# Holding the attention weights and the masks back until the first tile of x has landed, with fewer warm-up products, in a one-core decoder layer

## The chip, the cores and the metric

The kernel runs on one core of a Trainium2 chip. The metric is device time in microseconds (us); the time of a version is the median of its runs. TensorE (PE) multiplies matrices, VectorE (DVE), ScalarE (ACT) and GpSimd (POOL) work on tiles, SyncE (SP) issues most transfers. Each engine runs its own program in order, and the engines meet through semaphores. DMA issues are instructions of the engine that issues them (here SyncE, and ScalarE for three small ones).

## The reference

x is (32, 64, 256) in float32, the context has the same shape, and 16 heads are used. Three blocks follow one another, each on a layer norm of its input and with a residual:

```
x = x + self_attention(layernorm(x), w_qkv, w_out)      # causal over the first axis (32), heads of 16
x = x + cross_attention(layernorm(x), ctx, segment ids, W_kvc, W_dq, W_uq, W_qr, W_uk, W_kr, W_uv, W_o)
x = x + ternary_feed_forward(layernorm(x), weight, bias)
```

The change lies in the start of the first block, whose core is:

```
qkv = einsum('lne,fe->lnf', x, weight_qkv); q, k, v = split(qkv)
attn = softmax(where(causal, einsum('lnhd,mnhd->nhlm', q * SCALE, k), -inf))
out = einsum('nhlm,mnhd->lnhd', attn, v)
y = einsum('lne,fe->lnf', out, weight_out)
```

## The kernel before

The 2048 rows are 16 tiles of 128 rows. For the self attention tile t holds the 32 positions of 4 columns n, so a tile is read from DRAM through the view `x.rearrange("l (t n) e -> t n l e", n=4)`: 4 groups of 32 rows of 1 KB, rows 64 KB apart. The first phase (`step_a`, i from -2 to 19) is a software pipeline over these tiles; each engine runs its own version of step i, and the order of work inside a step is written out by hand. A second phase (`step_b`) does the cross attention and the feed forward.

In the first phase a tile goes through: load of x (SyncE, `load_x`), statistics (VectorE, L1177 and L1180), variance plus epsilon and the power of -0.5 (GpSimd, L453 and L455), normalised tile xh (VectorE, L1185), its turn by 128x128 blocks (TensorE, L778), the copy xt (ScalarE, L554), keys, queries (TensorE, both L786) and values (L801), four copies of the keys scaled by a mask column into kx (ScalarE, L585, which for tile 0 waits for both masks), copies of queries and values (ScalarE, L571 and L576), scores (TensorE, L822), causal mask (VectorE, L1192), softmax, weighting by the values (L838) and output projection (L849).

TensorE's program begins with products of a tile of ones with itself, written to `quad` and never read; after them it waits for the identity (`in_ident`) and starts the sweep of steps. In step -1 it does keys, queries and values of tile 0 and then the turn of tile 1, in that order; VectorE does the normalised tile 1 and then the statistics of tile 2; in step 0 it begins with the mask of tile 0.

SyncE's queue begins with the loads in the order of the quoted lines; `load_x(t)` waits until the statistics of tile t-2 are made. After the lines shown come wout, seg, kidx, wff and the bias, and then the steps.

```
load_x(0, 0)
load_wqkv(1)
load_wqkv(0)
load_x(1, 1)
load_wqkv(2)
load_x(2, 0)
```

ScalarE issues the identity and the two masks (`parity`, 3 KB, and `causal`, 16 KB), and then has its table loaded and used once (L549). The semaphore `x_in[0]` counts the landed loads of even tiles, 16 for each; `in_masks` counts both masks.

Of the kernel before, what the change touches and what calls it, by code (L numbers as in the profile page):

```python
# [37 lines left out]
def need(eng, sem, count):  # L38

    if count > 0:  # L40
        eng.wait_ge(sem, count)
# [42 lines left out]
def decoder_layer(nc, x, ctx_t, seg, w_qkv_t, w_out_t, w_kvc, w_kvc_t, w_dq, w_uq_t, w_qr,  # L84
                  w_uk_t, w_kr, w_uv_t, w_o, w_ff, b_ff, ident_c, causal_c, parity_c,
                  cos_c, sin_c, sin_q_c, kidx_c, x1_dram, out):
    with ExitStack() as ctx:
# [3 lines left out]
        def sem(name):  # L91
            return ctx.enter_context(nc.semaphore(name))
# [125 lines left out]
        x_in = [sem(f"x_in{p}") for p in range(2)]  # L218
# [94 lines left out]
        def _(eng):  # L313
            def load_x(t, p):

                need(eng, a_stat, t - 1)
                eng.dma_start(xall[:, t, :], x_cols[t]).then_inc(x_in[p], 16)

            def load_wqkv(f):
                eng.dma_start(wqkv[:, :, f * E:(f + 1) * E],  # L320
                              w_qkv_t[:, f * E:(f + 1) * E].rearrange("(k p) f -> p k f", p=P)).then_inc(in_wqkv[f], 16)


            load_x(0, 0)
            load_wqkv(1)
            load_wqkv(0)
            load_x(1, 1)
# [214 lines left out]
        @block.scalar  # L542
        def _(eng):
            eng.dma_start(ident[:, :], ident_c).then_inc(in_ident, 16)
            eng.dma_start(parity[:, :], parity_c).then_inc(in_masks, 16)
            eng.dma_start(causal[:, :], causal_c).then_inc(in_masks, 16)

# [225 lines left out]
        def _(eng):  # L773
# [168 lines left out]


            eng.wait_ge(fills, 1)
            for n in range(20):
                eng.matmul(quad[:, n % 4, 0:P], ones[:, :], ones[:, :], start=True, stop=True)
            eng.wait_ge(in_ident, 16)
            sweep(step_a)
# [516 lines left out]
```

## Time and profile before

| what | value |
|---|---|
| median of 3 runs | 347.32 us (346.38 to 348.71) |
| profiled execution, its own time | 347.17 us |
| its span | 345.3 us |
| its mean granted TensorE clock | 0.989 |
| busy: PE, DVE, ACT, POOL | 317.9, 279.8, 171.7, 174.9 us |

The span runs from the first to the last instruction; the time of the execution has 1.9 us more around it. In the rows below, times are microseconds from the start of the span, and a name such as L778 is a line of the kernel. "xh<-xall" names what is written and what is read. Rows with SPq or ACTq are issues of DMAs by SyncE or ScalarE, with the time that the issue itself took.

### The profile page before, as it was taken

How to read it: one execution, taken by the hardware profiler on the slowest of the kernel's cores; microseconds unless marked ns; L12 is line 12 of the kernel's file. 1: busy time of each engine (PE TensorE's matmuls, PEld its weight loads, DVE VectorE, ACT ScalarE, POOL GpSimd, SP SyncE). 2: the span in 40 equal slices, each digit the busy share in tenths (PEclk: the TensorE clock that was granted, in tenths of full speed). 3: DMA queues.
4: the chain of work that ended last, by engine and by line, in shares of the span. 5: the costliest groups of instructions: out<-in, count | busy, mean ns of one | idle time of the engine just before them, and what ended most of it. 6: DMA issues, size and time to landing. Idle time of an engine off the chain costs nothing.

```text
span 345.3 us, 13316 instructions
## 1 busy us (share of the span) xinstructions
PE 317.9 (92%) x5476; PEld 266.6 (77%) x5476; DVE 279.8 (81%) x581; ACT 171.7 (50%) x391; POOL 174.9 (51%) x224
## 2 busy tenths in 40 slices
PE   8989799998999989899999999999999999999671
PEld 8777587776877468788888888898998898887450
DVE  1499778786866447889989999999999999997954
ACT  1666456564654763446246337436535634733441
POOL 1354354444434064786555565655746656464532
PEclk9999999999999999999999999999999999999995
DMA  4540643534431234444223213123303311320000
GB/s 133 138 106 4 159 133 113 160 118 143 123 93 37 62 84 107 102 93 101 50 71 93 46 50 94 42 55 95 93 6 89 93 35 47 79 63 18 16 18 30
DMA packets 21804, 27.55 MB, mean 80 GB/s; under 512 B 7472, under 2 KB 17264, under 8 KB 21744
## 3 DMA queue, kind: packets, MB, share of 16 engines
q1 hardware_dynamic: 21312, 26.61, 29.4%
q8 instruction: 44, 0.72, 0.8%
q10 hardware_dynamic: 432, 0.09, 0.1%
q14 instruction: 16, 0.13, 0.1%
HBM read 12.53 MB, written 4.19 MB: 48 GB/s over the span
## 4 chain that ended last, share of the span: by engine, by line
PE 62%; DVE 15%; issue 8%; DMA 6%; POOL 4%; ACT 3%; SPq 0%; DVEq 0%; POOLq 0%; ACTq 0%
PE bank L966 15%; PE bank L1044 15%; PE quad L987 8%; DMA xall<-x 5%; PE quad L1017 4%; PE quad L1001 4%; PE bank L786 3%; PE bank L953 3%; DVE xh L1185 2%; PE bank L849 2%; POOL sd L294 2%; DVE rs L1202 2%; PE quad L822 2%; PE bank L778 2%; PE quad L838 1%
## 5 line engine op out<-in xcount | busy, mean ns | idle before, releaser
L301 POOL TENSOR_TENSOR pn<-pe,ri 128x512 f32<-128x512 f32 (+1 forms) x32 | 46.4, 1451 | 51.6 <-DVE ri L1206 51.6
L294 POOL TENSOR_TENSOR sd<-sm,mx 128x512 f32<-128x512 f32 (+1 forms) x32 | 46.5, 1452 | 38.3 <-DVE mx L1198 38.1
L1044 PE MATMUL bank<-wvo,kx 128*128 128x256 f32 x256 | 61.3, 387 | 1.9 <-ACT kx L668 1.6
L1044 PEld LDWEIGHTS bank<-wvo,kx 128*128 128x128 f32 x256 | 46.3, 190 | 8.1 <-ACT kx L668 2.3
L689 ACT ACTIVATE hsq<-late 128x256 f32<-128x256 f32 x16 | 6.7, 417 | 65.3 <-DVE late L1185 65.3
L585 ACT ACTIVATE kx<-bank,parity 128x256 f32<-128x256 f32 x64 | 25.1, 476 | 26.1 <-PE bank L786 26.1
L987 PE MATMUL quad<-kall,qq 64*64 64x64 f32 x2048 | 34.1, 220 | 1.3 <-issue 1.2
L987 PEld LDWEIGHTS quad<-kall,qq 64*64 64x64 f32 x2048 | 31.7, 135 | 3.6 <-issue 1.9
L966 PE MATMUL bank<-qct,wq_latent 96*128 96x128 f32 x256 | 34.0, 276 | 0.0
L786 PE MATMUL bank<-xt,wqkv 128*128 128x128 f32 x256 | 32.8, 281 | 0.5 <-ACT xt L554 0.5
L1202 DVE TENSOR_REDUCE rs<-pe 128x16 f32<-128x512 f32 (+2 forms) x33 | 30.2, 914 | 3.6 <-ACT pe L566 3.4
L786 PEld LDWEIGHTS bank<-xt,wqkv 128*128 128x128 f32 x256 | 29.8, 191 | 3.8 <-issue 2.2
L453 POOL TENSOR_TENSOR ve<-mv,ln_eps 128x1 f32<-128x1 f32 x48 | 11.6, 242 | 40.4 <-DVE mv L1180 40.4
L966 PEld LDWEIGHTS bank<-qct,wq_latent 96*128 96x128 f32 x256 | 31.1, 192 | 0.8 <-issue 0.8
L1198 DVE TENSOR_REDUCE mx<-sm 128x16 f32<-128x512 f32 (+2 forms) x33 | 30.7, 929 | 1.1
L966 PE MATMUL bank<-qct,wq_rope 96*128 96x128 f32 x256 | 31.5, 276 | 0.0
L966 PEld LDWEIGHTS bank<-qct,wq_rope 96*128 96x128 f32 x256 | 29.9, 192 | 1.0 <-ACT qct L663 0.4
L566 ACT ACTIVATE pe<-sd 128x512 f32<-128x512 f32 (+1 forms) x33 | 27.4, 829 | 6.3 <-POOL sd L294 6.3
L455 POOL TENSOR_TENSOR rstd<-ve,neg_half 128x1 f32<-128x1 f32 x48 | 27.1, 564 | 3.8
L1294 DVE TENSOR_TENSOR q_sin<-bank,sin_q 128x512 f32<-128x512 f32 x32 | 22.0, 686 | 3.0 <-PE bank L966 3.0
L1300 DVE TENSOR_TENSOR qq<-qq,q_sw 128x1024 f32<-128x1024 f32 x16 | 20.6, 1286 | 4.5 <-DMA q_sw<-q_sin 4.5
L658 ACT ACTIVATE pt<-quad 128x512 f32<-128x512 f32 x32 | 17.4, 594 | 11.7 <-PE quad L1001 11.6
(125 smaller groups left out, 614.2 us busy)
## 6 DMA issues: line engine op xcount, KB each, us to landing
q_sw<-q_sin SPq DMA_DIRECT2D x64, 128.0 KB, 2.3
xall<-x SPq DMA_DIRECT2D x16, 128.0 KB
x_dram<-x SPq DMA_DIRECT2D x16, 128.0 KB
qq<-w_o SPq DMA_DIRECT2D x4, 512.0 KB, 5.5
xall<-x_dram SPq DMA_DIRECT2D x16, 128.0 KB, 2.4
out<-res SPq DMA_DIRECT2D x16, 128.0 KB, 2.1
kall<-kall SPq DMA_DIRECT2D x8, 128.0 KB, 2.3
wqkv<-w_qkv_t SPq DMA_DIRECT2D x3, 256.0 KB, 5.2
```

Source lines behind the costliest of these rows:

```text
L294: eng.tensor_tensor(heads_in(sd, p, width, half), heads_in(sm, p, width, half), mx[:, p, some, None].to_broadcast([P, some.stop - some.sta ...
L301: eng.tensor_tensor(heads_in(pn, p, width, half), heads_in(pe, p, width, half), ri[:, p, some, None].to_broadcast([P, some.stop - some.sta ...
L455: eng.tensor_tensor(rt[:, p, :], vet[:, p, :], neg_half[:, :], ALU.pow).then_inc(done, 1)
L566: eng.activation(heads_in(pe, p, width, half), heads_in(sd, p, width, half), ACT.Exp, scale=scale).then_inc(done, 1)
L585: final = eng.activation(kx[:, p, :, j, :], a_kp, ACT.Copy, scale=parity[:, 2 + j:3 + j])
L786: final = eng.matmul(dst[:, f, :], wqkv[:, k, (f0 + f) * P:(f0 + f + 1) * P], xt[:, p, k, :], start=k == 0, stop=k == KT - 1)
L966: final = eng.matmul(bank[g][:, h * P:(h + 1) * P], w[:, 4 * g + h, :], qct[:, p, :], start=True, stop=True)
L987: final = eng.matmul(quad[64 * b:64 * b + 64, 2 + s, N * h:N * h + N], qq[rows[s], p, part, h, 64 * b:64 * b + 64], kall[rows[s], s ^ part ...
L1044: final = eng.matmul(b_y, ctxo[:, p, h, :], wvo[:, h, :], start=h == 0, stop=h == HP - 1)
L1198: eng.tensor_reduce(mx[:, p, half_heads(half)], heads_in(sm, p, width, half), AX.X, ALU.max).then_inc(done, 1)
L1202: eng.tensor_reduce(rs[:, p, half_heads(half)], heads_in(pe, p, width, half), AX.X, ALU.add).then_inc(done, 1)
L1294: eng.tensor_tensor(dst.rearrange("p h (b q) -> p (h b) q", b=BPT), src, table[:, None, :].to_broadcast([P, HP, N]), ALU.mult).then_inc(do ...
```

## The change

The change adds one wait to SyncE's queue, behind the load of x's first tile, and the same wait to ScalarE's program, behind the issue of the identity. It takes eight of the twenty products of ones away.

```
             load_x(0, 0)
+            eng.wait_ge(x_in[0], 16)
             load_wqkv(1)
             load_wqkv(0)
             load_x(1, 1)
...
             eng.dma_start(ident[:, :], ident_c).then_inc(in_ident, 16)
+            eng.wait_ge(x_in[0], 16)
             eng.dma_start(parity[:, :], parity_c).then_inc(in_masks, 16)
             eng.dma_start(causal[:, :], causal_c).then_inc(in_masks, 16)
...
             eng.wait_ge(fills, 1)
-            for n in range(20):
+            for n in range(12):
                 eng.matmul(quad[:, n % 4, 0:P], ones[:, :], ones[:, :], start=True, stop=True)
             eng.wait_ge(in_ident, 16)
             sweep(step_a)
```

## Rows read from the trace of the kernel before

**Rows 1.** The page's first part: busy time and share of each engine.

```profile
PE 317.9 (92%) x5476; PEld 266.6 (77%) x5476; DVE 279.8 (81%) x581; ACT 171.7 (50%) x391; POOL 174.9 (51%) x224
```

**Rows 2.** The chain of waits, 0 to 20 us: start, duration, what.

```profile
0.74 5.38 DMA xall<-x
...
8.55 0.42 PE bank L778 x2
...
9.43 1.17 PE bank L786 x8
...
10.63 1.57 ACT kx L585 x4
12.20 0.28 ACT qt L571
...
12.53 0.44 PE bank L778 x2
```

**Rows 3.** The timeline, 0 to 14 us: start, duration, what, [idle before <- releaser].

```profile
0.99 7.37 PE L946 MATMUL quad<-ones 128*128 128x128 f32 x40 [0.99 <-POOL ln_eps L448]
1.14 0.45 ACTq L545 DMA_DIRECT2D parity<-parity_c  x1
1.56 0.93 SPq L320 DMA_DIRECT2D wqkv<-w_qkv_t  x2
1.62 0.65 ACTq L546 DMA_DIRECT2D causal<-causal_c  x1
...
2.53 0.59 SPq L317 DMA_DIRECT2D xall<-x  x1
3.17 0.47 SPq L320 DMA_DIRECT2D wqkv<-w_qkv_t  x1
3.60 0.20 ACT L549 ACTIVATE table_loaded<-ones 128x1 f32<-128x1 f32 x1
...
6.68 0.56 SPq L317 DMA_DIRECT2D xall<-x  x1
...
8.69 0.43 DVE L1177 BATCH_NORM_STATS2 stat<-xall 128x6 f32<-128x256 f32 x1 [0.28 <-DMA xall<-x]
...
10.38 0.41 DVE L1185 TENSOR_SCALAR xh<-xall,mv,rstd 128x256 f32<-128x256 f32 x1 [0.94 <-POOL rstd L455]
...
10.99 0.43 DVE L1177 BATCH_NORM_STATS2 stat<-xall 128x6 f32<-128x256 f32 x1 [0.20 <-DMA xall<-x]
...
11.32 1.03 PE L801 MATMUL bank<-wqkv,xt 128*128 128x256 f32 x4
...
13.74 0.69 DVE L1192 TENSOR_TENSOR sm<-quad,causal 128x512 f32<-128x512 f32 x1 [2.00 <-PE quad L822]
```

**Rows 4.** Line 946 alone, 4 to 5 us, then 6.5 to 7 us: min/median/max ns.

```profile
L946 PE MATMUL quad<-ones x7: 421/421/421, 3.7 to 5.0; 128*128 128x128 f32 x7
...
L946 PE MATMUL quad<-ones x6: 275/275/414, 6.3 to 7.0; 128*128 128x128 f32 x6
```

**Rows 5.** Stretches: busy time, granted clock, DMA share, GB/s.

```profile
2.50:3.00 0.50, 0.50 (x4) 0.50 (x4) 0.00 (x0) 0.50 (x1) 0.00 (x0) 1.00 0.57 35
...
3.50:4.00 0.50, 0.50 (x4) 0.50 (x4) 0.00 (x0) 0.29 (x2) 0.00 (x0) 1.00 1.02 328
...
7.00:7.50 0.50, 0.50 (x7) 0.50 (x6) 0.00 (x0) 0.00 (x0) 0.29 (x2) 1.00 0.28 98
```

**Rows 6.** DMA issues: KB each, median us from issue to landing.

```profile
wqkv<-w_qkv_t SPq DMA_DIRECT2D x3, 256.0 KB, 5.2
...
wff<-w_ff SPq DMA_DIRECT2D x1, 256.0 KB, 3.2
...
causal<-causal_c ACTq DMA_DIRECT2D x1, 16.0 KB, 5.1
```

**Rows 7.** The page's queue row of instruction fetches, and the chain at 39.6 us.

```profile
q8 instruction: 44, 0.72, 0.8%
...
39.61 1.88 issue
```

More of the change, by code:

```diff
@@ L324, in _ @@
             load_x(0, 0)
+            eng.wait_ge(x_in[0], 16)
             load_wqkv(1)
@@ L544, in _ @@
             eng.dma_start(ident[:, :], ident_c).then_inc(in_ident, 16)
+            eng.wait_ge(x_in[0], 16)
             eng.dma_start(parity[:, :], parity_c).then_inc(in_masks, 16)
@@ L944, in _ @@
             eng.wait_ge(fills, 1)
-            for n in range(20):
+            for n in range(12):
                 eng.matmul(quad[:, n % 4, 0:P], ones[:, :], ones[:, :], start=True, stop=True)
```

## Prediction

> **What bounds the kernel now.** I read the page's first part, then the chain of waits, then the timeline of the first 14 us, then the stretches of that time. TensorE is busy for 92% of the span, VectorE for 81% [rows 1], but these averages hide what matters here: the change touches only the first microseconds, and there nothing computes before data arrives. In the chain [rows 2] the reader is to see that the first link is the load of the first x tile: issued at 0.74 us, landed 5.38 us later, at 6.12. From there it is one serial path: statistics and reciprocal root (to 8.4), the turn of tile 0 at 8.55, its keys at 9.43, the four scaled copies into kx at 10.63, the copy of the queries at 12.20, then the turn of tile 1 at 12.53. The turn of tile 1 is the gate through which every later tile follows, each step waiting for results of the step before. So a shift of that gate is a shift of the end, unless something later moves too; the sum below is made for that one time, 12.53.
>
> **The products of ones.** They are 40 records (two a product) from 0.99 to 8.36 [rows 3]. Early ones take 421 ns and start 0.21 us apart (seven from 3.7 to 5.0); after 6.5 they take 275 ns [rows 4]. This is TensorE at its level of 1.2 GHz, then at 2.4; the granted clock reads 1.00 in both stretches [rows 5], so the durations tell the level. Now they end just before the turn of tile 0 could start (8.55), so they cost nothing. Twelve products are 24 records: the first at 1.0, the rest from about 1.4 in steps of 0.21, the last starting at 6.1 and ending near 6.5. With x landed earlier, twenty would hold the turn until 8.4; twelve don't. Removing eight products is worth nothing by itself, it only clears the way. Its cover against a cost is that the engine has reached its upper level by then, which this execution shows to happen between 6.3 and 6.5, at the very end of the twelve.
>
> **When x0 lands (T).** Today the load has the first two weight loads (issued from 1.56) and the masks (1.14 and 1.62) beside it [rows 3]. Bounds: as now, 5.38 us after issue; or as x2, issued at 6.68, whose statistics were released at 10.99, 4.3 us [rows 3]. That gives T between 5.0 and 6.1. For little gain speaks that the weights' bytes come only from about 3.1: the DMA moves 35 GB/s in 2.5 to 3.0 and 328 in 3.5 to 4.0 [rows 5]. For a gain speaks that x0 then still had 3 us to go. A peculiar stretch tells how x loads run: around 7.0 to 7.5, the DMA share is 0.28 at 98 GB/s [rows 5], about four and a half engines of 16, while x1 and the value weights are outstanding. I read it as four engines that carry the x tiles whole and so finish last. The Trainium skill, "DMA: Bandwidth & Descriptors", section on why a DMA increments its semaphore by 16, says that a DMA is spread over the largest number of engines, up to 16, that divides the outermost sizes of both sides; x's side starts with a dimension of 4, so the page gives four engines, and by that rule the trace's 0.28 agrees. I take T = 5.4, a little nearer to the x2 row than to the present.
>
> **The weights, now behind a wait.** SyncE is held at the wait until T; queued behind it are all its loads. By the present issue times [rows 3] they leave at T for the keys' weights, T+0.5 queries' weights, T+1.0 x1, T+1.6 values' weights, T+2.2 x2, then wout and the small ones. The keys' weights: a 256 KB load took 3.2 us (wff) at best, 5.2 for the three of wqkv [rows 6]; keys of tile 0 want them at T+3.3 (9.43 less 6.12). With the DMA otherwise empty I take 3.2: hidden by 0.1 us. At 5.2 they would cost 1.9 there, 1.0 of it eaten by an early x. The queries' weights at T+0.5+3.2, perhaps 0.8 later behind the first (256 KB at 328 GB/s [rows 5]): T+4.5 against a need at T+4.2; kx is being copied meanwhile for 1.57 us, which hides it. The values' weights are needed at T+5.2 (11.32 less 6.12) and are the last in line: their quarter on x's four engines, 64 KB at 98 GB/s, is 0.65 us behind x1's T+4.6 of the next part, so T+5.3; with 1.03 us of work they end at T+6.4, hidden too, since tile 1 is later still (below).
>
> **x1, the term that decides.** It was issued at 2.53 and its statistics were released at 8.69, 6.1 us; xh of it is complete at 10.79, which is 2.1 later [rows 3], ready 1.7 us before the gate. Now it is issued at T+1.0. By bytes: first bytes of the weights at T+1.5 (1.56 to about 3.1 now); the quarter of 512 KB that lies on x's four engines is 128 KB, at 98 GB/s 1.35 us; x1 itself 1.35; some 0.4 to be signalled: T+4.6. By the x2 row T+1.0+4.3 = T+5.3, by its own row T+7.1. I take T+4.9, between the bytes and x2's row, as nothing is left over from an x tile before it. The gate then opens at T+4.9+2.1+0.1 = T+7.1, which is 12.5 with T = 5.4, against 12.53. The Trainium skill, same page, "Rules for kernel authors", says to issue a DMA early and wait late so that its fixed cost overlaps; this change does the reverse, the fixed cost of four loads now comes after x0's. By that rule one would expect a loss, which is the second rival below; the trace bears out the fixed part (about 1.5 us from issue to bytes).
>
> **Masks and ScalarE.** The two masks leave at T and T+0.5. The causal one took 5.1 us [rows 6], beside everything else; 3 us if undisturbed would be my guess from the 256 KB row. kx needs both: its first copy could start at T+4.5, and kx plus queries' copy (1.9 us) must be done by T+7.1, so masks up to T+5.2 cost nothing; at T+5.6 they cost 0.4. I take zero. Behind the wait on ScalarE sits its table load: from the first mask's issue to the end of the table's first use is 2.66 us (1.14 to 3.80) [rows 3]; the turned tile needs ScalarE at T+2.87. Hidden by 0.2 us; if not, a few tenths.
>
> **The rest of SyncE's queue.** x2 leaves at T+2.2 = 7.6 instead of 6.68 and lands by its row at 11.9, at worst (6.1) 13.7. VectorE takes its statistics ahead of the mask of tile 0 at 13.74 [rows 3], needing 0.6 us: hidden by 1.2, at worst late by 0.6. wout, seg, wff move by 0.9 and are wanted only from tile 0's output projection on. GpSimd's queue isn't touched; it issues none of the moved loads.
>
> **Instruction stream.** Eight products fewer are 32 fewer TensorE instructions. Instructions are fetched in 44 pieces of 16 KB [rows 7] (10952 weight loads and matmuls, some 250 a piece), so every later boundary falls elsewhere in the steps. One wait named issue, at 39.61 for 1.88 us inside a burst of small matmuls [rows 7], may be such a fetch come late. It can vanish (minus 1.9), or another can appear (plus 1.9). I take zero.
>
> **Sum.** Gate at 12.5 against 12.53: 0.0, against the profiled execution's own 347.17 us (span 345.3, 1.9 around it); the median shown is 347.32, 0.15 above. Forecast 347.2. Bounds: T from 5.0 to 6.1 and x1 from T+4.6 to T+7.1 give a gate from 11.8 to 15.4, minus 0.7 to plus 2.9; the upper end would need both worst rows at once, and I take it as 1.8.
>
> **Rivals.**
> 1. x0 gains its full 1.1 us and x1 follows at the byte rate: gate near 11.8, 346.5. For it: the empty DMA. Against it: it needs masks and table load hidden too. Chance 0.17.
> 2. Slower: the wait for x0 is replaced by one for x1. Place: VectorE's second statistics, ahead of the gate. Price: 1 us for each us that x1 lands after 10.4, the point from which it decides. With x0 still at about 5.9 (its slowness its own) and x1 5.0 us after issue: 11.9, plus 1.5, 348.7. Chance 0.20.
> 3. TensorE is not at 2.4 GHz for tile 0, because the products end sooner and it then stands for a microsecond. Keys and queries (2.05 us) and values (1.03) take about twice as long, up to plus 3 less what waits hide, with the next tile's keys after them plus 3 in all: 350.2. Against it: the level rose before the twelve would end. Chance 0.12.
> 4. A fetch wait vanishes, 345.3, or appears, 349.1: 0.07 each.
> The forecast itself (within 0.6 us): 0.37.
>
> **How the numbers follow.** The range 345.3 to 349.5 holds the forecast and all but the clock case and tails. About 1% (3.5 us) is what a measurement of this kernel can tell from no change; only the clock case with something added reaches it above, nothing but two gains together below: faster 0.04, same 0.87, slower 0.09.
>
> **What the changed profile would show.** x0's wait on VectorE ends at 5.0 to 5.9 instead of 6.12; the products end near 6.5; keys of tile 0 before 9.2; statistics of x1 released by its DMA at 10.0 to 10.9; the turn of tile 1 at 12.0 to 13.2, released by VectorE's xh and no longer by the queries' copy; tile 0's matmuls at 275 ns (421 would be the third rival); the wait at 39.61 there or not. I am wrong if the end moves by more than the gate does, or if masks or weights release the keys' copy.

## The result and the profile after

The changed kernel takes 349.19 us (median of 20 runs) beside 347.27 us of the kernel before on the same chip: ratio 1.0063, 95% interval 1.0042 to 1.0085, so about 2.2 us slower, clear of noise though under 1%. The profiled execution took 348.55 us, its span 346.6. All ratios, here and below, leave out executions more than 1.5% above the fastest of their kernel (one of them, of the wide products with the count kept, took 521 us), while the mean clocks count every execution.

The timeline of the changed kernel, 0 to 15 us (start, duration, what, idle before and its releaser; line numbers are one or two higher than before), answers to [rows 3]:

```profile
0.99 4.75 PE L948 MATMUL quad<-ones 128*128 128x128 f32 x24 [0.99 <-POOL ln_eps L449]
4.87 0.93 SPq L320 DMA_DIRECT2D wqkv<-w_qkv_t  x2
...
4.95 0.43 DVE L1179 BATCH_NORM_STATS2 stat<-xall 128x6 f32<-128x256 f32 x1 [4.95 <-DMA xall<-x]
...
5.84 0.59 SPq L317 DMA_DIRECT2D xall<-x  x1
...
7.06 0.20 ACT L551 ACTIVATE table_loaded<-ones 128x1 f32<-128x1 f32 x1
...
7.28 0.41 PE L780 MATMUL bank<-ident,xh 128*128 128x128 f32 x2 [1.53 <-DVE xh L1187]
...
8.16 3.68 PE L788 MATMUL bank<-xt,wqkv 128*128 128x128 f32 x16 [0.47 <-ACT xt L556]
...
10.24 1.57 ACT L587 ACTIVATE kx<-bank,parity 128x256 f32<-128x256 f32 x4 [2.13 <-PE bank L788]
11.13 0.43 DVE L1179 BATCH_NORM_STATS2 stat<-xall 128x6 f32<-128x256 f32 x1 [4.00 <-DMA xall<-x]
...
11.68 1.13 PE L803 MATMUL bank<-wqkv,xt 128*128 128x256 f32 x4
...
12.83 0.41 DVE L1187 TENSOR_SCALAR xh<-xall,mv,rstd 128x256 f32<-128x256 f32 x1 [0.94 <-POOL rstd L456]
...
13.34 0.41 PE L780 MATMUL bank<-ident,xh 128*128 128x128 f32 x2 [0.54 <-issue]
...
14.53 0.69 DVE L1194 TENSOR_TENSOR sm<-quad,causal 128x512 f32<-128x512 f32 x1 [0.26 <-PE quad L824]
```

From its chain of waits the load of x0, and from the timeline of the kernel before its keys and queries:

```profile
0.74 4.11 DMA xall<-x
```

```profile
9.43 2.05 PE L786 MATMUL bank<-xt,wqkv 128*128 128x128 f32 x16 [0.47 <-ACT xt L554]
```

The reader is to see four things. x0 lands 1.3 us earlier (0.74 + 4.11 = 4.85 against 6.12). The turn of tile 0 follows at 7.28, again 1.3 earlier. From there the gain melts: keys and queries take 3.68 us where they took 2.05, and x1, issued at 5.84 and no longer at 2.53, lands only at 11.1. The turn of tile 1, the gate, stands at 13.34 against 12.53 [rows 2]: 0.8 us late. The last thing it needs is xh of tile 1, complete at 13.24 (12.83 + 0.41); values of tile 0 end at 12.81.

The stretches of the same execution (busy of PE, PEld, DVE, ACT, POOL, then granted clock, DMA share, GB/s) tell why keys and queries were slow:

```profile
6.00:7.00 1.00, 0.00 (x0) 0.00 (x0) 0.28 (x1) 1.00 (x1) 0.60 (x2) 1.00 0.71 208
...
8.00:9.00 1.00, 0.84 (x4) 0.84 (x5) 0.00 (x0) 0.11 (x1) 0.00 (x0) 0.61 0.55 158
9.00:10.00 1.00, 1.00 (x7) 1.00 (x6) 0.00 (x0) 0.00 (x0) 0.00 (x0) 0.50 0.71 246
...
12.00:13.00 1.00, 0.81 (x4) 0.38 (x2) 0.17 (x1) 0.42 (x2) 0.71 (x2) 1.00 0.59 169
```

Before, the clock reads 1.00 in every microsecond up to 22, as in this one:

```profile
10.00:11.00 1.00, 1.00 (x12) 1.00 (x11) 0.42 (x2) 0.37 (x1) 0.34 (x1) 1.00 0.97 277
```

The products tell when TensorE reached 2.4 GHz: from 4.8 us on they take 275 ns and no longer 421. Line 948 alone, 5 to 5.5 us (min/median/max ns):

```profile
L948 PE MATMUL quad<-ones x7: 275/275/294, 4.8 to 5.5; 128*128 128x128 f32 x7
```

TensorE then stood idle from 5.74 to 7.28, did the short turn, stood again until 8.16, and fell to 1.2 GHz (granted 0.50) from about 8.2 to 11.6.

The waits called issue at the end of the first phase, from the chain of waits, 85 to 110 us, of the changed kernel:

```profile
91.88 1.91 issue
...
94.88 2.38 issue
...
98.34 1.61 issue
...
101.04 2.40 issue
...
104.52 1.21 issue
```

Before they were 1.33, 2.38, 1.30, 2.40 and 1.20 us; they grew by 0.9 in sum, and the wait at 39.61 [rows 7] is gone. From the first mask to the last of the 16 tiles the first phase takes 89.74 us (14.53 to 104.27) against 89.94 (13.74 to 103.68). So most of the gate's shift survives (0.6 of 0.8 us), and the instruction stream adds nothing to it here. The other 0.7 us by which this span is longer come in the second phase, where I did not trace them.

### The profile page after: what moved, and what is told of

Same layout as the page of the kernel before. It is cut to its first block, busy times and chain, and to the rows that moved or that the text cites. A ratio compares the mean times of both kernels' runs of the same rounds, so it can differ in the third digit from the quotient of the medians.

```text
span 346.6 us, 13284 instructions
## 1 busy us (share of the span) xinstructions
PE 318.2 (92%) x5460; PEld 266.3 (77%) x5460; DVE 279.7 (81%) x581; ACT 171.8 (50%) x391; POOL 174.8 (50%) x224
## 3 DMA queue, kind: packets, MB, share of 16 engines
HBM read 12.53 MB, written 4.19 MB: 48 GB/s over the span
## 4 chain that ended last, share of the span: by engine, by line
PE 55%; DVE 19%; DMA 9%; issue 9%; POOL 5%; ACT 3%; SPq 1%; DVEq 0%; POOLq 0%; ACTq 0%
PE bank L1046 14%; PE bank L968 13%; PE quad L989 7%; DMA xall<-x 6%; PE quad L1019 4%; PE quad L1003 4%; PE bank L788 3%; PE bank L955 2%; DVE xh L1187 2%; DVE rs L1204 2%; POOL sd L294 2%; PE quad L824 2%; DVE qq L1296 1%; POOL pn L301 1%; DVE pt L1213 1%
## 5 line engine op out<-in xcount | busy, mean ns | idle before, releaser
L788 PE MATMUL bank<-xt,wqkv 128*128 128x128 f32 x256 | 34.5, 290 | 0.5 <-ACT xt L556 0.5
L788 PEld LDWEIGHTS bank<-xt,wqkv 128*128 128x128 f32 x256 | 31.4, 200 | 3.8 <-issue 2.6
L454 POOL TENSOR_TENSOR ve<-mv,ln_eps 128x1 f32<-128x1 f32 x48 | 11.6, 242 | 43.2 <-DVE mv L1182 43.2
```

The source lines that it names most:

```text
L788: final = eng.matmul(dst[:, f, :], wqkv[:, k, (f0 + f) * P:(f0 + f + 1) * P], xt[:, p, k, :], start=k == 0, stop=k == KT - 1)
```

## The experiments

Every run has its ratio to the kernel before, taken beside it on the same chip (5 rounds). The mean granted clock over all timed executions is given where it matters: a stretch of L us at 0.50 lowers it by L/2 over the span, 0.001 is 0.35 us. For the kernel before it was between 0.9854 and 0.9871 in the series of the experiments (0.9868 in the first). This mean is not of the start alone: every profile has 8 to 10 us at 0.50 at its end, and some have another stretch of 3.4 us at 0.50 (near 43, 146 or 322 us). A lower mean says that clock was lost, and only the stretches of a profile say where.

### The parts of the change

**Twelve products alone.**

```
-            for n in range(20):
+            for n in range(12):
```

> Only the twelve products, no waits. In the kernel before, the products end at 8.36 and the turn of tile 0 starts at 8.55. Theory X (the loss comes from x1 landing late behind the wait, and TensorE's idle time): without the waits x0 lands near 6.1 as before and x1 near 8.7; TensorE stands from about 5.7 or 6.5 to 8.5, up to 2.8 us. If idle time drops its level, keys of tile 0 run at granted clock 0.50 and the turn of tile 1 comes up to 1.7 us late, ratio 1.002 to 1.005; if the level holds, ratio 1.000 within 0.002. Rival Y (the loss is a shift of instruction fetches by 32 instructions): the whole loss of the change shows here, ratio 1.004 to 1.008, with granted clock 1.00.

Measured: 1.0064 (1.0037 to 1.0091), mean clock 0.9793. As much as the whole change loses, with no wait added. Its profile: x0 lands where it did, TensorE idles from 6.2 to 8.6, and keys and queries of tile 0 run at half clock. Two of its stretches:

```profile
7.00:8.00 1.00, 0.00 (x0) 0.00 (x0) 0.01 (x1) 0.00 (x0) 0.75 (x2) 1.00 0.27 97
...
10.00:11.00 1.00, 1.00 (x7) 1.00 (x6) 0.41 (x1) 0.00 (x0) 0.48 (x1) 0.50 0.87 254
```

And its chain of waits:

```profile
9.47 3.54 PE bank L786 x16
13.01 0.86 PE bank L801 x4
13.87 0.22 PE bank L778 x2
```

The gate is near 13.8 (the chain has 13.87, the timeline 13.71), later than with the whole change, and the last mask comes 1.7 us later than before (105.36 against 103.68). Both the level and the instruction count could be the cause, which a later group tells apart.

**Both waits, twenty products.** The two `wait_ge` lines of the change, nothing else.

> Both waits, twenty products. Theory X1 (x1's landing decides): x0 lands at 4.9, the turn of tile 0 waits for the products (near 7.3 to 8.4), x1 lands at 11.1, turn of tile 1 near 13.3 as after the change, ratio to before 1.003 to 1.008. Rival X2 (TensorE's level of 1.2 GHz decides): with products up to the turn of tile 0 the clock stays 1.00 and the ratio falls to 0.998 to 1.002.

Measured: 1.0022 (0.9987 to 1.0058), mean clock 0.9856, granted 1.00 in the profile's first 18 us. A third of the loss by the ratio, though this interval and the change's overlap, and the gate all the same at 13.35. Its chain of waits goes through the values' weights and not through the clock:

```profile
0.74 4.27 DMA xall<-x
...
6.64 5.21 DMA wqkv<-w_qkv_t
...
11.90 1.13 PE bank L803 x4
...
13.35 0.41 PE bank L780 x2
```

The values end at 13.03 and xh of tile 1 at 13.24, so both late transfers meet at the same gate, x1 last by 0.2 us. The gate of the changed kernel's profile (13.34) is therefore that of x1: the half clock before it cost nothing at this gate.

**Only SyncE's wait, twelve products** (the weights and x1 are held, the masks are not).

> Twelve products, wait only on SyncE (weights and x1), masks issued at once. Theory X1: all of the loss is here, x0 at 4.9 to 5.2, x1 near 11, turn of tile 1 near 13.3, ratio 1.004 to 1.008. Rival (masks): the masks' share is missing and the ratio is 1.000 to 1.003.

Measured: 1.0029 (1.0000 to 1.0059), mean clock 0.9854. Gate at 13.34. The masks held nothing up in any run (the copy into kx is released by the keys); I had expected 1.004 or more here, and the ratio came out just inside the band of the masks' rival. What it lacks to the change's is 1.2 us, of which its higher mean clock can make up to 1.0; in its profile the granted clock is 1.00 in tile 0, after 1.02 us of idle time.

**Only ScalarE's wait, twelve products.**

> Twelve products, wait only on ScalarE (masks). x0 lands near 6.0 with the weights beside it; the masks land near 9 and the first copy into kx starts at 10.6 as before or up to 0.5 later. Theory X1: ratio within 0.002 of that of the twelve products alone. Rival (masks): ratio 1.004 or more.

Measured: 1.0040 (1.0008 to 1.0073), mean clock 0.9799. As the twelve products alone, within the intervals: x0 at 5.7, clock 0.50 from 10 to 13.3 us.

### TensorE's level or its instruction count

**Twelve products and eight small ones, no waits.**

```
-            for n in range(20):
+            for n in range(12):
                 eng.matmul(quad[:, n % 4, 0:P], ones[:, :], ones[:, :], start=True, stop=True)
+            for n in range(8):
+                eng.matmul(quad[0:32, n % 4, 0:32], ones[:, 0:32], ones[:, 0:32], start=True, stop=True)
```

> No waits; twelve full products and then eight of 32 by 32, so the instruction count of TensorE is that of the kernel before, and the products end near 6.5 instead of 8.4. Theory C (the loss of the twelve comes from TensorE's level falling to 1.2 GHz in its idle time): granted clock 0.50 in keys of tile 0 in the profile or in most executions, ratio 1.004 to 1.009 as for the twelve alone. Rival F (it comes from 32 instructions fewer, which move the instruction fetches): ratio 0.998 to 1.002, and the wait near 39.6 is back.

Measured: 1.0022 (0.9996 to 1.0048), mean clock 0.9827: between the bands. The profile has the clock at 0.50 for over six microseconds and all three projections at half speed, from the chain of waits:

```profile
9.61 3.78 PE bank L786 x16
13.39 1.71 PE bank L801 x4
```

Its first mask is at 16.25, 2.5 us late. The clock thus falls with the count restored. The ratio is 0.0042 under that of the twelve alone, with a mean clock higher by 0.0034: the clock can make 1.2 of these 1.5 us, and the count is not excluded by this run alone.

**Twelve products of 256 columns, no waits** (the tile of ones is 256 wide and `0:2 * P` its columns).

> No waits; twelve products of 256 columns: instruction count of the changed kernel (32 fewer), TensorE busy until near 8. Theory C: granted clock 1.00 throughout, ratio 0.996 to 1.001 (the wait near 39.6 gone, little else). Rival F: ratio 1.004 to 1.009 as for the twelve alone.

Measured: 1.0037 (1.0015 to 1.0059), mean clock 0.9861. The level is held, and it is slower all the same. I first read this as the price of 32 instructions fewer.

**The same with eight small products behind**, so that the count is that of before.

> No waits; twelve wide products and eight of 32 by 32, so the count of TensorE's instructions is that of the kernel before and its level is held. If the 0.37% of the twelve wide ones belongs to the count: 0.998 to 1.002. If it belongs to the wide products: 1.002 to 1.005.

Measured: 1.0055 (1.0026 to 1.0084). The count is not the cause of this loss: with it restored the wide products are as slow or slower. In both profiles they end late (9.0 us, and 9.0 with the small ones) and put the turn of tile 0 at 8.86 to 8.9 instead of 8.55; that explains 0.3 us, the rest of their 1.3 stays open.

**The change with the count restored** (eight small products behind its twelve).

> The change with eight products of 32 by 32 behind its twelve, so that TensorE has the instruction count of the kernel before. If the fetches make about half of the change's loss: ratio 1.002 to 1.004, with the waits near 92, 98 and 104 us back at 1.3, 1.3 and 1.2 us and that near 40 us back. If the fetches are no part of it: 1.005 to 1.008, as the change.

Measured: 1.0054 (1.0024 to 1.0085), mean clock 0.983. Nothing comes back beyond noise. The issue waits went back to 1.33, 1.30, 1.20, and the one at 40.44 (1.60 us) returned, as expected, and the two cancel. Its profiled execution (347.27 us, its fastest) is of interest for the level: TensorE stood idle for 1.46 us, nearly as long as in the changed kernel's, and kept 2.4 GHz. From the timeline:

```profile
7.59 0.41 PE L780 MATMUL bank<-ident,xh 128*128 128x128 f32 x2 [1.46 <-DVE xh L1189]
...
8.47 2.05 PE L788 MATMUL bank<-xt,wqkv 128*128 128x128 f32 x16 [0.47 <-ACT xt L556]
```

The gate is at 13.37 all the same.

**The change with its twelve products wide.**

> The change with its twelve products 256 columns wide, so that TensorE is busy until near 8, with the count of the change. If the level makes part of the change's loss: granted clock 1.00 in keys of tile 0, mean clock as before, ratio 1.003 to 1.005. If the level hides behind the late gate: first mask at 14.5 all the same and ratio 1.005 to 1.008.

Measured: 1.0026 (0.9997 to 1.0056), mean clock 0.9876, clock 1.00 in tile 0, gate at 13.03. Holding the level takes 0.0037 off the change's ratio; the two intervals overlap a little.

**32 instructions more, no waits:** sixteen full and twelve small products.

> No waits; sixteen full products and twelve of 32 by 32: 32 TensorE instructions more than before, the products ending near 8. Theory F (fetch boundaries matter): the pieces of 16 KB fall elsewhere, and the ratio leaves 1.000 by 0.003 or more one way or the other, with other issue waits in the chain after 30 us. Rival (only the number of busy products matters, by TensorE's level): ratio 0.998 to 1.002 and the same issue waits as before.

Measured: 0.9960 (0.9931 to 0.9988). The count does matter in this direction. The first phase takes 88.17 us from first to last mask (13.42 to 101.59) instead of 89.94, and the four kernels with 32 more have 86.4 to 88.2 against 88.4 to 91.3 of the eight with the count of before, that kernel among them. Its issue waits in the chain:

```profile
90.24 1.19 issue
...
92.52 2.36 issue
...
95.96 1.19 issue
...
98.23 2.39 issue
...
101.71 1.34 issue
```

In sum they are 8.5 us, against 8.6 before and 9.5 in the changed kernel, and none over 1.1 us is left near 40 us, where before had 1.88: this kernel has the better side of both. A step has some 225 TensorE instructions (789 recorded matmuls in the seven steps from 40 to 81 us, each with a weight load) and a fetched piece about 250, so that a boundary seems to stay near one place of the step; that a fetch is what such a wait waits for is inferred, no row names it.

### The order and the spread of the loads

**x1 ahead of SyncE's wait, twelve products.**

```
             load_x(0, 0)
+            load_x(1, 1)
             eng.wait_ge(x_in[0], 16)
             load_wqkv(1)
             load_wqkv(0)
-            load_x(1, 1)
```

> The changed kernel with x1 loaded ahead of SyncE's wait, its weights still behind. Theory X1 (x1 behind the wait opens the gate late): x1 lands near 8 instead of 11.1, the turn of tile 1 near 12.0 to 12.5, released by queries or values, first mask near 13.5 instead of 14.5; the ratio is 0.003 below that of the change, 1.002 to 1.005 with the level low, which twelve products leave. Rival: the weights, now last, hold the values; first mask stays at 14.5 and the ratio at 1.006.

Measured: 1.0009 (0.9985 to 1.0033), mean clock 0.9846. The timeline shows x1's statistics at 7.25 in place of 11.13:

```profile
5.07 1.44 SPq L320 DMA_DIRECT2D wqkv<-w_qkv_t  x3
...
5.15 0.43 DVE L1179 BATCH_NORM_STATS2 stat<-xall 128x6 f32<-128x256 f32 x1 [5.15 <-DMA xall<-x]
...
7.25 0.42 DVE L1179 BATCH_NORM_STATS2 stat<-xall 128x6 f32<-128x256 f32 x1
...
11.10 1.84 PE L803 MATMUL bank<-wqkv,xt 128*128 128x256 f32 x4
```

What is left is the level: the values take 1.84 us instead of 1.03, gate at 12.77. It was lost here after only 1.22 us of idle time.

**The same with twenty products.**

> As the last one with twenty products. Theories C and X1 together: clock 1.00, first mask at 12.7 to 13.4, ratio 0.997 to 1.000. If F holds, no different from the last one beyond 0.002.

Measured: 0.9983 (0.9960 to 1.0006), mean clock 0.9875; gate at 11.70, released by the queries' copy, first mask 12.92. With both causes gone the loss is gone, and the gate is 0.8 us ahead of before; a gain in the time is not clear of noise.

**The order alone:** x0, x1, then the weights, no waits.

> The kernel before with x1 loaded ahead of the weights, no waits, twenty products. Theory X1 (x1 behind the weights is never needed early, what counts is when x0, then x1, then the values' weights land): x0 near 6, the keys' weights later than before because x1 goes ahead of them on the same engines, first mask 13.5 to 14.5, ratio 1.000 to 1.003; the gain seen with x1 first behind a wait then belongs to x0 landing at 5.0. Rival (the order alone makes that gain): ratio 0.997 to 0.999.

Measured: 0.9984 (0.9955 to 1.0012), first mask 13.16; the gate 11.94, x0's statistics at 5.64. That x0 lands earlier by the order is not shown: in kernels with no wait on SyncE and the order of before its statistics start anywhere from 5.73 to 6.26. The ratio is that of order and waits together (0.9983), and neither is clear of 1.

**x laid out tile by tile in DRAM, nothing else changed.**

```
-        x_cols = x.rearrange("l (t n) e -> t n l e", n=NPT)
+        x_cols = x
-        "x": lay(x),
+        "x": lay(np.asarray(x).reshape(L, NT, NPT, E).transpose(1, 2, 0, 3).reshape(NT, P, E)),
```

> The kernel before with x laid out tile by tile in DRAM (the host hands it over in that order, as it does with the other inputs), so that a tile's load has 128 rows in its outermost dimension. Theory S (an x tile rides on four DMA engines only): the DMA share is 1 and not 0.28 while x tiles are moved, x0 lands near 3.5 to 4.5 and x1 before 6, later x loads take 3 us or less in place of 5 to 6, ratio 0.985 to 0.995. Rival: x tiles are slow for another reason, landing times and ratio as before within 0.002.

Measured: 0.9925 (0.9891 to 0.9960). x0 lands at 3.1 us. A stretch of its trace:

```profile
2.50:3.00 0.50, 0.50 (x4) 0.50 (x4) 0.00 (x0) 0.50 (x1) 0.00 (x0) 1.00 1.11 298
```

And the timeline:

```profile
3.16 0.43 DVE L1177 BATCH_NORM_STATS2 stat<-xall 128x6 f32<-128x256 f32 x1 [3.16 <-DMA xall<-x]
```

The DMA share is 1.11 where it was 0.57 [rows 5] before, and from 2.5 to 7 us it stays at 0.9 or above, where before it had fallen to 0.28 [rows 5]. VectorE's whole wait for x loads falls from 7.4 us to 3.8. So the x tile had been riding on about a quarter of the engines. The layout also puts the rows of a tile side by side instead of 64 KB apart, and no run separates the two; but 98 GB/s at a share of 0.28 is 22 GB/s for a busy engine and 328 at 1.02 is 20 [rows 5], so the engines that moved x were few and not slow. Not all of the gain is at the start: the first mask is 1.6 us earlier (12.19), and the first phase is 1.6 us shorter (88.37 us), with no issue wait near 40 us left although the count is that of before.

**The change with the same layout.**

> The changed kernel with the same layout of x. If the loss of the change came from x1 queueing on four engines, the change is now worth nothing or gains: x0 near 3.3, x1 near 8, and the ratio is that of the layout alone within 0.002; the twelve products still leave TensorE idle, so the level may be low. If the reversed order itself costs (issue to bytes 1.5 us twice), the ratio is 0.002 to 0.006 above that of the layout alone.

Measured: 0.9908 (0.9875 to 0.9940), first mask 11.32 against 12.19 of the layout alone. With x quick, no cost of the change is seen. Two things go with that. The mean clock was 0.9900 here and 0.9859 for the layout alone, up to 1.4 us, so a small cost may be hidden. And x0 lands so early (2.9 us) that the twelve products last up to the first turn (6.15, without idle time before it), and the clock stays at 1.00 in tile 0; twenty products hold that turn until 7.03. The earlier first mask is not kept: the last comes at 100.50 against 100.56.

**Layout and 32 instructions more.**

> No waits, x laid out tile by tile, sixteen full products and twelve small (32 instructions more). If the two gains add: ratio 0.988 to 0.990 (0.9925 times 0.996). If one gain takes the other's place: 0.992 to 0.994.

Measured: 0.9857 (0.9816 to 0.9897), from six executions, one of them left out: by the median the fastest kernel of this study. Its first phase is 86.35 us long (12.21 to 98.56).

**The same with both waits.**

> As the last one with both waits of the change. With x on all DMA engines the waits cost or give at most 0.002: ratio within 0.002 of the last one's. If holding the weights back is a gain once x is quick (first mask 11.3 against 12.2), 0.002 to 0.003 below it.

Measured: 0.9912 (0.9881 to 0.9943), mean clock 0.9815, 0.9840 without the waits. 0.005 above its neighbour, against both expectations; the profiles differ by 0.3 us at the first mask. The clock can make 0.9 of the 1.9 us. Why the waits take the rest is not settled; part may be the few executions of the neighbour.

**x1 ahead of the wait and 32 instructions more, in x's own layout.**

> The change with x1 loaded ahead of SyncE's wait, sixteen full products and twelve small. If the gains add (0.9983 with twenty products, 0.996 for 32 instructions more): 0.993 to 0.996, first mask near 13, first phase 88 us from first to last mask instead of 90. If not: 0.997 to 1.000.

Measured: 0.9930 (0.9905 to 0.9954). The two gains add, within the interval (0.9983 times 0.996 is 0.9943); it beats both kernels without touching the layout. The profile doesn't show the first mask near 13 that I expected but one at 14.11, x0 having landed at 6.22 us; it is of the slowest of 13 executions (347.98 us, median 344.92). The first phase is 88.05 us long, as expected.

## Why the prediction was wrong

The range held the median (349.19 in 345.3 to 349.5), and so did "within 1%". The forecast of no movement did not hold: the kernel moved by 1.0063, clear of its interval. A measurement of this kernel tells less than the 1% that I allowed it: the interval is 0.2% to either side. And one of my own signs of being wrong came true: the gate moved by 0.8 us, the profiled span by 1.3 and the time by 2.2.

**The products of ones: the step that failed.** I wrote that the removal is worth nothing by itself and that its cover is the upper level, reached between 6.3 and 6.5 and so at the very end of the twelve. It was reached, by 4.8 us already, and then lost: the twelve products end at 5.74 (I had 6.5), the engine stands for 1.5 us, and 1.2 GHz comes back at about 8.2; tile 0's keys and queries take 421 ns each, my own sign of the third rival. The same number alone, without waits, costs 2.2 us (1.0064). By the mean clock (0.9868 in the next series less 0.9825) the change lost 0.0043 of the span or 1.5 us at most; putting the eight products back took 1.4 us off (1.0063 less 1.0022), making its products wide 1.3 (less 1.0026), each in another series and with intervals that overlap a little. This was the third rival, and it was given 0.12 because I asked whether the level would be reached and not whether it would be kept. The Trainium skill, "TensorE: Matmul & The Clock Gate", section "Why this matters for your kernels", advises against long idle gaps of TensorE between bursts of matmuls, as they make throughput drop. The pauses here (1.5 and 0.5 us around the short turn) are shorter than those it names, and the level fell all the same; here the measurement decides. In other profiles it outlasted 1.46 us of idle time: removing products costs nothing for certain only if the rest run up to the first turn.

**x1 and the values' weights: mis-sized.** The term was T+4.9; measured 11.1 less 4.85, T+6.3. The load took 5.3 us from issue, between the rows of 4.3 and 6.1 that bounded it, and far from the bytes' 3.6: in 8.00 to 8.50 us the DMA moved only 68 GB/s. The values' weights behind it came at T+6.8 (11.85 less 5.01, in the run with both waits and twenty products) instead of T+5.3. T itself was 4.85 and not 5.4, under my lower bound of 5.0. The gate came 0.8 us late instead of 0.0. The second rival named this mechanism; both waits with twenty products measure it at 1.0022, 0.8 us. In the profiled execution of the change the two delays run in parallel up to the one gate, and x1's alone sets it: 13.34 with the clock at 0.50, 13.35 and 13.37 in the two runs with the clock at 1.00. The prices don't simply add: 0.0064 for the twelve products alone and 0.0022 for the waits alone, 0.0063 together; with x0 earlier TensorE's idle time is shorter, 1.5 us against 2.4. With the level held the change's ratio falls to 1.0022 or 1.0026, which suggests that the low level costs time in other executions than the profiled one; no kept trace shows where. The same twelve products with the masks not held stand at 1.0029. Holding the masks had no price beside the twelve products alone (1.0040 and 1.0064), so I put that down to executions that kept the level, which is argued and not shown. The 0.4 us that I added for the signal of the landing is shown by no run either.

**Right.** That x0 would land earlier (by 1.3 us), that x rides on four engines' worth of DMA, that keys' and queries' weights are hidden (the keys started on xt at 8.16), that masks and table load are hidden (table used at 7.06, xt wanted ScalarE at 7.72), and that a shift of the gate reaches the end of the first phase (0.6 of 0.8 us).

**The instruction stream: zero, by two things that cancel.** The wait at 39.61 vanished, as one of the fourth rivals said, and the later ones grew. Restoring the count in the change gave nothing beyond noise (1.0063 and 1.0054). That 32 more would gain 0.4% no step of mine had.

**Not settled.** How the loss divides between the level and x1 in the changed kernel, beyond the estimate above; why the level fell in some executions and not in others with the same idle time; the wide products' remaining 1.0 us; the loss of the waits in the last layout run; and what exactly an issue wait waits for.

## What to carry to other kernels

Let warm-up matmuls reach to the first real work; taking a few away cost more here than the waits that were being tuned. The granted clock in stretches of a microsecond shows it, but one profile may miss it: look at the mean clock of many executions too. Before reordering loads, look whether the DMA share while one is moved is 1 or a fraction: a load over four engines was repaired here by its layout, and hardly by holding others back. When transfers are held behind a wait, list every one of them, for the last in line may set the pace, here x1 and the values' weights.

## What the hardware showed that I had not expected

The level fell after short pauses: 1.5 us idle, 0.4 us of work and 0.5 us idle came before it in the changed kernel, 1.2, 0.4 and 0.5 us with x1 ahead of the wait. It was kept after 1.0, 0.4 and 0.5 us with the wait on SyncE alone, and after 1.5, 0.4 and 0.5 us with the count restored. So the length of the pause alone does not decide. The executions of the changed kernel have mean clocks from 0.973 to 0.990, and the mean over a dozen tells more than one profile.

x0 or x1 over a quarter of the engines takes 4.1 to 6.1 us from issue to landing. Laid out tile by tile, x0 lands 2.1 to 2.4 us after issue and x1, with the weights beside it, 3.1 to 4.1. The Trainium skill, "DMA: Bandwidth & Descriptors", section on why a DMA increments its semaphore by 16, ties the number of engines to the outermost sizes; the traces agree, with the share going from 0.28 (4.5 engines of 16) to above 1 once 128 rows are outermost.

Adding 32 TensorE instructions of no use ahead of the work made the first phase 1.8 us shorter, and another 2.0 us shorter with the other layout (88.37 to 86.35), while the eight kernels with 32 fewer have a first phase of 89.2 to 90.5 us, around the 89.94 of before.
